# Two global attentions: buffer memsets and weight loads placed in the norm ahead of them, and the wait for the moved tokens placed at the value products

**Profile.** How to read it: one execution, slowest core, us unless ns; L and a number is a source line. 1 busy time by engine, 2 the same in 40 slices (tenths; PEclk the granted TensorE clock), 3 DMA queues, 4 the chain that set the end, 5 groups by cost and what they waited for, 6 DMA issues and landing times. The chain is left out here.

```text
span 2446.7 us, 46128 instructions; the slowest of 8 cores (2437.0 to 2446.7 us)
## 1 busy us (share of the span) xinstructions
PE 2112.7 (86%) x15633; PEld 1316.6 (54%) x15633; DVE 1628.9 (67%) x4046; ACT 1373.5 (56%) x3073; POOL 1145.2 (47%) x1034
## 2 busy tenths in 40 slices
PE   4599999736999999999999999999486996899993
PEld 2477777434555555555555555555145554455542
DVE  4587788454777778787877778785234663677852
ACT  4288888412566666666666666666122552366661
POOL 2111211001799999889999999999202002000000
PEclk9799999756899999999999999999675996699995
DMA  4222222022111212031221212010303000121101
GB/s 154 66 44 42 50 48 48 3 49 61 22 39 53 52 40 66 13 80 26 60 50 40 65 40 59 20 53 17 98 6 68 1 1 15 22 28 29 27 21 26
DMA packets 100801, 104.20 MB, mean 43 GB/s; under 512 B 71140, under 2 KB 89286, under 8 KB 97302
## 3 DMA queue, kind: packets, MB, share of 16 engines
q1 hardware_dynamic: 100566, 101.24, 18.4%
HBM read 44.34 MB, written 26.63 MB: 29 GB/s over the span
## 5 line engine op out<-in xcount | busy, mean ns | idle before, releaser
L1561 DVE TENSOR_REDUCE a_part_max<-a_psM 128x1 f32<-128x448 f32 (+1 forms) x1600 | 982.8, 671 | 308.6 <-PE a_psM L1427 307.8
L1534 ACT ACTIVATE a_prob<-a_psS 128x448 f32<-128x448 f32 (+1 forms) x1800 | 821.8, 540 | 365.3 <-PE a_psS L1441 360.3
L1441 PE MATMUL a_psS<-a_QS,a_KS 97*128 97x448 f32 (+1 forms) x1800 | 675.7, 392 | 10.1 <-DMA a_QS<-a_neg 6.2
L1427 PE MATMUL a_psM<-a_KS,a_QS 96*128 96x448 f32 (+1 forms) x1792 | 661.6, 391 | 26.0 <-DVE a_part_max L1561 13.6
L1335 POOL TENSOR_TENSOR a_sums<-a_sums,a_prob 128x448 f32<-128x448 f32 x448 | 523.0, 1167 | 64.3
L1335 POOL TENSOR_TENSOR a_sums<-a_prob 128x448 f32<-128x448 f32 x448 | 510.8, 1161 | 33.3 <-ACT a_prob L1534 33.3
L1441 PEld LDWEIGHTS a_psS<-a_QS,a_KS 97*128 97x128 f32 x1800 | 339.1, 190 | 267.8 <-ACT a_prob L1534 142.9
L1427 PEld LDWEIGHTS a_psM<-a_KS,a_QS 96*128 96x128 f32 (+1 forms) x1792 | 336.0, 192 | 118.1 <-DVE a_part_max L1561 75.3
L1456 PE MATMUL a_psO<-a_prob,a_V 128*32 128x448 f32 (+1 forms) x3456 | 398.8, 544 | 0.0
L512 ACT ACTIVATE na_S<-na_S,na_low 112x280 f32<-112x280 f32 x448 | 223.4, 524 | 60.8 <-DVE na_low L544 58.3
L446 PE MATMUL na_psT<-ident,na_S 112*100 112x112 f32 (+1 forms) x1344 | 203.4, 264 | 17.2 <-ACT na_probT L500 12.8
(11 more groups left out here) (288 smaller groups left out, 1920.2 us busy)
## 6 DMA issues: line engine op xcount, KB each, us to landing
scratch_a_part<-a_O SPq DMA_DIRECT2D x56, 224.0 KB
a_sides<-scratch_a_part SPq DMA_DIRECT2D x8, 1568.0 KB, 7.6
scratch_na_qk<-np_parts SPq DMA_DIRECT2D x14, 448.0 KB, 2.6
na_QS<-scratch_na_qk SPq DMA_DIRECT2D x64, 98.0 KB
na_KS<-scratch_na_qk SPq DMA_DIRECT2D x64, 98.0 KB
a_KS<-a_k_hi SPq DMA_DIRECT2D x16, 392.0 KB
a_QS<-a_q_hi SPq DMA_DIRECT2D x16, 392.0 KB
scratch_a_den<-a_D SPq DMA_DIRECT2D x224, 1.8 KB
```

The costliest lines, as they stand in the source:

```text
L1427: mm = pe.matmul(psM[0:QC, bank + i, 0:KB], QS[u % qk.bufs][SPLIT_ROWS, QC * c:QC * (c + 1)], KS[u % qk.bufs][SPLIT_ROWS, KB * kb:KB * (kb ...
L1441: pe.matmul(psS[:, n % RING, 0:TB], KS[u % qk.bufs][r, P * c:P * (c + 1)], QS[u % qk.bufs][r, TB * s:TB * (s + 1)], start=True, stop=True) ...
L1534: act.activation(prob[:, n % PROBS, :], psS[:, n % RING, 0:TB], ACT.Exp, scale=scale).then_inc(exp_done, 1)
L1561: dve.tensor_reduce(part_max[0:QC, seg[0] % 2, at:at + len(pairs)], psM[0:QC, bank:bank + len(pairs), 0:KB], AX.X, ALU.max).then_inc(item_ ...
```

**Timings so far.**

| what | us |
|---|---|
| device time, median of 3 | 2444.9 |
| profiled execution: own time / span of the slowest core | 2448.47 / 2446.7 |
| TensorE busy in the span | 2112.7 (86%) |
| a2: norm's last token block written / preparation's first instruction | 574.85 / 578.41 |
| a2: last copy of values starts / attention's first instruction | 603.74 / 604.86 |
| a3: the norm ahead of it writes its last block / next stage's first instruction | 2041.77 / 2042.72 (0.95 later) |
| a3: norm's last token block written / preparation's first instruction | 2060.42 / 2063.99 |
| a3: last copy of values starts / attention's first instruction | 2084.82 / 2093.65 |

**Reference program.**

```python
def _ln_t(v, eps=1e-05):
    m = jnp.mean(v, axis=-1, keepdims=True)
    s = jnp.var(v, axis=-1, keepdims=True)
    return (v - m) / jnp.sqrt(s + eps)
...
    t = t + _L2_attn_ref(_ln_t(t), ...)      # 8 heads of 32
    t = t + _L2_ffn_ref(_ln_t(t), ...)
    t = t + _L3_attn_ref(_ln_t(t), ...)      # 8 heads of 8
    t = t + _L3_ffn_ref(_ln_t(t), ...)
...
        # inside each attention, for batch b and head h
        attn = jnp.einsum('bhnd,bhmd->bhnm', q, k) * scale
        attn = jax.nn.softmax(attn, axis=-1)
        out = jnp.einsum('bhnm,bhmd->bhnd', attn, v)
```

**Change tried.**

`layer_norm` of each attention is given the object `qk` (class `Projected`) as `ex`, and its memsets and loads now run in the norm's block, ahead of the norm's own work on GpSimd and SyncE. The norm's moves into Taug count on a semaphore of `qk`; SyncE no longer waits for them at the norm's end, and TensorE waits for them in the preparation, ahead of the value products. The weights of the values are held in `qk` for the whole attention, and `qk` has semaphores of its own, cleared where the attention's room is given back. The clears cover the same elements as before, in another order.

```diff
@@ -852,7 +852,7 @@
             mm.then_inc(summed, 1)
 
 
-def layer_norm(nc, core, tk, name, src, dst, gain=None, shift=None, onto=False, taug=None, ex=None):
+def layer_norm(nc, core, tk, name, src, dst, gain=None, shift=None, onto=False, taug=None, ex=None, here=None):
 
 
 
@@ -873,6 +873,8 @@
         mean_ready, centred, squared, var_ready, std_done, rec_done, spread_done, scaled, out_done, augmented, ones_set = map(
             sem, ("mean_ready", "centred", "squared", "var_ready", "std_done", "rec_done", "spread_done", "scaled",
                   "out_done", "augmented", "ones_set"))
+
+        augmented = augmented if here is None else here
         xc, sq = (sb(w, [P, NB, TB]) for w in ("xc", "sq"))
         std, rec = (sb(w, [QT, NB, PER]) for w in ("std", "rec"))
         pm, pr = (ctx.enter_context(nc.psum_tensor(f"{name}_{w}", [P, P_BANKS, 512], F32)) for w in ("pm", "pr"))
@@ -964,7 +966,7 @@
             def _(pool):
                 if ex is not None:
                     ex.clear(pool)
-                    pool.wait_ge(ex.cleared, 2)
+                    pool.wait_ge(ex.cleared, ex.clears)
                 pool.memset(taug[C:CA, 0:HALVES * tk.n], 1.0).then_inc(ones_set, 1)
                 if taug.shape[1] > HALVES * tk.n:
 
@@ -980,7 +982,8 @@
                     for h in range(HALVES):
                         at = tk.n * h + TB * j
                         sp.dma_start(taug[0:C, at:at + TB], dst[rows(h), tk.cols(j)]).then_inc(augmented, 16)
-                sp.wait_ge(augmented, 16 * HALVES * NB)
+                if here is None:
+                    sp.wait_ge(augmented, 16 * HALVES * NB)
 
 
 def values_width(hd):
@@ -994,7 +997,11 @@
 class Projected:
 
 
-    def __init__(self, hd, NQ, steps, queries, keys, sb):
+    def __init__(self, nc, ctx, name, hd, NQ, steps, queries, keys, wq, wk, wv, V, sb):
+        held = StageSemaphores(nc, ctx)
+        self.cleared, self.w_here, self.qk_here, self.taug_here = (
+            held(f"{name}w_{what}") for what in ("cleared", "w_here", "qk_here", "taug_here"))
+        self.from_dram, self.V = (wq, wk, wv), V
         self.hd, self.NQ, self.N = hd, NQ, N
         self.per = min(HEADS, P // hd)
         self.rows = self.per * hd
@@ -1012,6 +1019,30 @@
 
         self.blocks = [(x, j, h) for x in (1, 0) for j in range(self.of[x][0].blocks) for h in range(HALVES)]
         self.n_keys = keys[0].blocks * HALVES
+        self.wv = sb("wv", [CA, HEADS * values_width(hd)])
+        self.clears = 3 * self.bufs + 1
+
+    def clear(self, pool):
+
+        n = 0
+        for q, k in zip(self.QS, self.KS):
+            whole = self.hd != COL
+            for x, value in ((q[0:MAX_ROW, 0 if whole else self.NQ:self.QW], 0.0),
+                             (k[0:MAX_ROW + 1, 0 if whole else N:NPAD], 0.0), (k[MAX_ROW:MAX_ROW + 1, 0:N], 1.0)):
+                if n >= 1:
+                    pool.wait_ge(self.cleared, n)
+                pool.memset(x.bitcast(F32), value).then_inc(self.cleared, 1)
+                n += 1
+        pool.wait_ge(self.cleared, n)
+        pool.memset(self.V[:, HEADS * NCH * values_width(self.hd):], 0.0).then_inc(self.cleared, 1)
+
+    def load(self, sp):
+        wq, wk, wv = self.from_dram
+        for half in range(HALVES):
+            for x, wx in enumerate((wq, wk)):
+                sp.dma_start(self.w[rows(half), x, :].rearrange("c (h m) -> c h m", h=HEADS),
+                             wx[:, :, 0:self.hd].rearrange("h c m -> c h m")).then_inc(self.qk_here, 16)
+        sp.dma_start(self.wv[:], wv).then_inc(self.w_here, 16)
 
     def weights(self, g, n):
         x, j, h = self.blocks[n]
@@ -1042,66 +1073,45 @@
 LAYOUTS = 6
 
 
-def prepare_attention(nc, core, name, hd, wq, wk, wv, taug, V, qk):
+def prepare_attention(nc, core, name, hd, taug, V, qk):
 
 
     VN = values_width(hd)
     BANKS = 4
     with ExitStack() as ctx:
         held = StageSemaphores(nc, ctx)
-        w_here, ready, qk_here, cleared, v_cleared = (
-            held(f"{name}_{what}") for what in ("w_here", "ready", "qk_here", "cleared", "v_cleared"))
+        ready = held(f"{name}_ready")
         copied = [held(f"{name}_copied_{e}") for e in ("act", "dve")]
         projected, hi_done, lo_done, laid_out = (held(f"{name}_{what}") for what in ("projected", "hi_done", "lo_done", "laid_out"))
 
         def sb(what, shape, dt=F32):
             return ctx.enter_context(nc.sbuf_tensor(f"{name}_{what}", shape, dt))
-        w = sb("w", [CA, HEADS * VN])
+        w = qk.wv
         ps = ctx.enter_context(nc.psum_tensor(f"{name}_ps", [P, BANKS, 512], F32))
         psJ = ctx.enter_context(nc.psum_tensor(f"{name}_psJ", [P, BANKS, 512], F32))
         block = ctx.enter_context(nc.Block())
         chunks = V[:, 0:HEADS * NCH * VN].rearrange("p (h n d) -> p h n d", h=HEADS, n=NCH)
         NJ = len(qk.blocks)
-        if hd == 32:
-            clears = [(x[0:MAX_ROW, qk.NQ:qk.QW].bitcast(F32), 0.0) for x in qk.QS]
-            clears += [(x[0:MAX_ROW + 1, N:NPAD].bitcast(F32), 0.0) for x in qk.KS]
-        else:
-            clears = [(x[0:MAX_ROW, :].bitcast(F32), 0.0) for x in qk.QS]
-            clears += [(x[0:MAX_ROW + 1, :].bitcast(F32), 0.0) for x in qk.KS]
-        clears += [(x[MAX_ROW:MAX_ROW + 1, 0:N].bitcast(F32), 1.0) for x in qk.KS]
 
         @block.sync
         def _(sp):
-            for half in range(HALVES):
-                for x, wx in enumerate((wq, wk)):
-                    sp.dma_start(qk.w[rows(half), x, :].rearrange("c (h m) -> c h m", h=HEADS),
-                                 wx[:, :, 0:hd].rearrange("h c m -> c h m")).then_inc(qk_here, 16)
-            sp.dma_start(w[:], wv).then_inc(w_here, 16)
-            sp.wait_ge(cleared, len(clears))
+            sp.wait_ge(qk.cleared, qk.clears)
             for x, through in ((1, qk.n_keys), (0, NJ)):
                 sp.wait_ge(lo_done, through)
                 for dst, part in qk.layouts(0, x):
                     sp.dma_start(dst, part).then_inc(laid_out, 16)
             sp.wait_ge(laid_out, 16 * LAYOUTS)
 
-        @block.gpsimd
-        def _(pool):
-            for n, (x, value) in enumerate(clears):
-                if n >= 1:
-                    pool.wait_ge(cleared, n)
-                pool.memset(x, value).then_inc(cleared, 1)
-            pool.wait_ge(cleared, len(clears))
-            pool.memset(V[:, HEADS * NCH * VN:], 0.0).then_inc(v_cleared, 1)
-
         @block.tensor
         def _(pe):
-            pe.wait_ge(qk_here, 16 * 2 * HALVES)
+            pe.wait_ge(qk.qk_here, 16 * 2 * HALVES)
             for n in range(NJ):
                 if n >= BANKS:
                     pe.wait_ge(lo_done, n - BANKS + 1)
                 pe.matmul(psJ[0:qk.rows, n % BANKS, 0:qk.width(n)], qk.weights(0, n), qk.tokens(n),
                           start=True, stop=True).then_inc(projected, 1)
-            pe.wait_ge(w_here, 16)
+            pe.wait_ge(qk.w_here, 16)
+            pe.wait_ge(qk.taug_here, 16 * qk.n_keys)
             for n in range(NCH):
                 if n >= BANKS:
                     pe.wait_ge(copied[n % 2], (n - BANKS) // 2 + 1)
@@ -1776,6 +1786,7 @@
         self.w2s = sb("w2s", [P, G, C])
         self.b2s = sb("b2s", [WR, C])
         self.sel_in = sb("sel_in", [WR, G, P])
+        self.clears = 2
 
     def clear(self, pool):
         pool.memset(self.b2s[:], 0.0).then_inc(self.cleared, 1)
@@ -2146,10 +2157,11 @@
                 def osb(what, shape, dt=F32):
                     return own.enter_context(nc.sbuf_tensor(f"{name}_{what}", shape, dt))
                 V = osb("V", [P, HEADS * NCH * VN + COL])
-                qk = Projected(hd, HALVES * tk.n, 2 if tk is OWN else NB, (tk, T), (ALL, T2), osb)
+                qk = Projected(nc, own, name, hd, HALVES * tk.n, 2 if tk is OWN else NB, (tk, T), (ALL, T2),
+                               d[f"{name}_q"], d[f"{name}_k"], d[f"{name}_v"], V, osb)
                 with nc.sbuf_tensor(f"{name}_Taug", [CA, NPAD], F32) as Taug:
-                    layer_norm(nc, core, ALL, f"{name}_ln", X2, T2, taug=Taug)
-                    prepare_attention(nc, core, f"{name}p", hd, d[f"{name}_q"], d[f"{name}_k"], d[f"{name}_v"], Taug, V, qk)
+                    layer_norm(nc, core, ALL, f"{name}_ln", X2, T2, taug=Taug, ex=qk, here=qk.taug_here)
+                    prepare_attention(nc, core, f"{name}p", hd, Taug, V, qk)
                 attention(nc, core, name, hd, qk, 2 if tk is OWN else NB, V, *room)
             return room[-1]
```

**Estimate beforehand.** The prediction took each short stage to end with whichever engine finishes last. Gains of 6.0 and 10.1 us less 1.0 us made 15.1 us off 2444.9, so 2430 us, range 2425 to 2436.

**Outcome.** Run time went down by 0.82%.

| | ratio to the kernel before, 95% interval | in us, of about 2448 for the kernel before |
|---|---|---|
| changed kernel | 0.9918 [0.9902, 0.9935] | 20 faster (16 to 24) |

A forecast was written before the change was run, and what follows sets the result against it.

The forecast's parts named there:

- the first term: First attention: norm ends when SyncE has issued its moves, TensorE starts about 0.9 us later, so the stage ends 6.0 us earlier.
- The steps: Second attention: clears hold the norm, TensorE starts at 2065.8 instead of 2068.44, layouts 7.2 us later, attention 10.1 us earlier.
- The value products: Second attention's preparation: they take 16.6 us from TensorE's start and end about 2083.3 with stage change, just under attention's start.
- The price of the extra semaphore clearing and barrier: End of each attention: one more semaphore clearing with a barrier costs 0.5 us each, 1.0 us in all.
- The rival: Attentions: one per cent less granted clock adds 21 us, kernel about 2451 us; chance of slower by over 0.2%: 0.02.

**Why the prediction was right.**

The prediction had 15.1 us off: 6.0 in the first attention, 10.1 in the second, and 1.0 back for a longer stage change at the ends of the two attentions. Measured, from the norm's first TensorE instruction to attention's first in the median of the cores, were 6.3 and 9.8 us, and 0.35 us back, 15.8 in sum. The whole kernel came out 20 us faster by its slowest core, with an interval of 16 to 24, and 2431.99 us as the median of all runs; the mean of its eight cores fell by 18.3 us (±1.8, twice the standard error). Some sizes inside the sum were off, and the first term hit in part by luck; both are told below.

**The main cause.** Two things left the chain that ends the preparation, and each is worth about half. The clears of the second attention's buffers, 19.1 us of GpSimd, no longer stand between the projections and the layout copies: with them alone put back, that attention starts 49.6 us after its norm instead of 41.1, and 8.5 of its 9.8 us are lost, nothing in the first. The weights are there when the preparation starts: with the loads alone put back, 5.2 us are lost in the first attention and 3.6 in the second, 8.8 together. (These 8.5 and 8.8 us add up to more than the 16.1 gained, as in the second attention both stand in one chain.) The late wait for the moved tokens gave a third, small part: with the wait alone put back at the norm's end, 1.2 us are lost in the first attention and nothing in the second. With all three put back, both attentions started 48.2 and 51.0 us after their norms, as in the kernel before (47.7 and 50.9), and the mean of the cores was 17.0 us (±1.9) above the changed kernel's.

**First attention.** The step was: the norm ends when SyncE has issued its moves, and TensorE starts about 0.9 us behind, 6.0 us earlier. In the trace of the changed kernel it is so on all cores, 1.0 to 1.2 us behind the issue instead of 0.9. The size hit in part by luck. Core 0, from which the 6.0 was read, ran the norm in 24.1 us in the kernel before, where the median of the cores is 25.7, and in the changed kernel it gained 4.1 us and not 6.0. The difference is TensorE's clock. From the norm's first TensorE instruction to the preparation's, by the granted clock of that stretch (0.50 is 1.2 GHz and 1.00 is 2.4 GHz), the cores took:

| kernel, first attention | cores at 0.50, us | the other cores, us |
|---|---|---|
| before | 25.7 to 25.8 (5 cores) | 24.1 at 0.57 (2 cores), 20.8 at 0.75 |
| changed | 20.0 (4 cores) | 18.1 to 18.5 at 0.59 (4 cores) |
| loads alone put back | 24.2 to 24.5 (7 cores) | 22.6 at 0.58 |
| wait for the landings alone put back | 21.3 (4 cores) | 19.6 to 19.9 at 0.59 (3 cores), 16.3 at 0.81 |

At a clock of 0.50 the gain is 5.8 us, of which the loads are 4.4 and the late wait 1.3. It is the forecast 6.0 less 0.3 for the stage change; the 6.3 between the medians has 0.5 us of clock in it, as four of the eight cores had a higher clock in the changed kernel's execution and three in that of the kernel before. Windows over the norm on cores 0 and 1 of the changed kernel (busy us and instructions of each engine; then the granted clock; share of the DMA engines; GB/s):

```profile
core 0: us, PE busy (x) PEld busy (x) DVE busy (x) ACT busy (x) POOL busy (x), PEclk, DMA share, GB/s
550.00:568.00 18.00, 16.89 (x104) 13.01 (x104) 5.29 (x12) 4.47 (x9) 8.86 (x8) 0.50 0.24 47
...
core 1: us, PE busy (x) PEld busy (x) DVE busy (x) ACT busy (x) POOL busy (x), PEclk, DMA share, GB/s
556.00:574.00 18.00, 14.53 (x106) 11.09 (x106) 5.04 (x12) 4.36 (x9) 8.55 (x7) 0.59 0.30 64
```

Core 0 ran the whole norm at 1.2 GHz and reached its preparation after 20.0 us, core 1 had 2.4 GHz for a part of it and took 18.2 us. Between cores of one execution of one kernel this is up to 1.8 us, more than the whole stage change. The Trainium skill, "TensorE: Matmul & The Clock Gate", section "What's actually happening", states that how many matmuls run before the clock rises varies from run to run. Here it varied between the cores of one execution as well, 0.50 against 0.59 in these windows.

**Second attention.** The steps were: the clears, put ahead of the norm's memsets, let GpSimd end 19.1 us later and hold the norm, so TensorE gains 2.6 us; the layouts leave 7.2 us after TensorE's start; attention gains 10.1 us. Measured: TensorE 2.6 us earlier, the layouts 7.0 us after its start, attention 9.8 us earlier. The missing 0.3 us lies behind the layouts' start: from there to attention the forecast took 10.6 us over from the kernel before, and core 0 of the changed kernel took 11.1 (2054.07 to 2065.15); why is open. That GpSimd holds that norm was tested by itself: with only the first pair of buffers cleared there, TensorE started after 19.9 us instead of 23.1, and attention after 37.9 instead of 41.1.

**The value products** were forecast to end just under the layouts, 16.6 us after TensorE's start. That size was off: they ended 13.9 us after it (2060.95), well ahead of the layouts, and the clock in them was higher: 0.86 in the changed kernel's window from 2053 to 2061, against 0.64 in the window from 2075 to 2085 of the kernel before, core 0 in both. It cost nothing, since the layouts end last. The last copy of values in the changed kernel:

```profile
2060.72 0.23 ACT L1128 ACTIVATE a_V<-a3p_ps 128x72 f32<-128x72 f32 x1 [0.62 <-PE a3p_ps L1118]
```

**The price of the extra semaphore clearing and barrier** was sized at 0.5 us an attention, which no row gave. From the issue of attention's last store to the first issue of the stage behind it the mean of the cores went from 3.67 to 3.81 us in the first attention and from 2.69 to 2.90 us in the second: 0.14 and 0.21 us, a third of the forecast. A second profile of the kernel before has 3.66 and 2.55 us, so the price is known to some 0.15 us only.

**The rival**, a lower granted clock in a tighter sequence, did not come. The median granted clock of a core, over the runs that the ratio uses, was 0.909 in the changed kernel; in the kernel before it was 0.905, in the runs beside the variants. Attention itself, from its first matmul to the last output copied out of PSUM, took 1122.9 us in the first attention before and 1122.1 after, 285.8 and 284.0 us in the second (medians of the cores).

**What stays open.** The ratio gives 20 us and the mean of the cores 18.3 (±1.8), where the stretches give 16.1 less 0.35. The rest of 2.5 to 4 us lies just outside both ranges. The three moved parts don't account for it: put back together they cost 17.0 us (±1.9) in the mean of the cores, where the stretches give 16.7. What is left is the kernel with all three put back against the one before, 1.4 us less (±2.0) by the mean of the cores and 3.9 us less by the ratio, with an interval that holds zero. A second profile of the kernel before spent 2339.0 us outside the two stretches, the first 2342.5, the changed kernel 2340.6. Whether what is left of the change (the held semaphores and weights, the order of the clears) gains a microsecond or two is not settled.

**What to carry to other kernels.**

At a stage's end list, for each engine and for the DMA queue, when it is done, and move work out of a stage only from the chain that ends last. What the same move is worth depends on the others: in the second attention the moved loads were worth at most 1.3 us behind the clears and 3.6 us without them. Work put into an earlier stage must fit under what ends last there: 19.1 us of clears ahead of 2.9 us of memsets, in a norm that otherwise handed over after 19.9 us, cost 3.2 us, while a third of them would have been enough: with one of the three pairs of buffers cleared there and the others in the preparation, nothing of the 3.2 us was lost. Read such terms on all cores rather than on one, and compare cores at the same granted clock, as the clock within the stage made them differ by up to 1.8 us. Where the slowest of eight cores scatters too much to show a part of 3 us, the mean of the cores may show it.

**What the runs showed of the hardware.**

- A memset on GpSimd took time by the elements of a partition, not by the partitions: 2.71 us for 1x3136 and about 2.77 for 97x3200 (5.54 for one of each), 0.75 us for 96x784.
- The clears beside the norm cost VectorE nothing: its subtraction of 128x392 took 0.56 us beside GpSimd's memsets and without them. The Trainium skill, "SBUF — State Buffer", section "Who interferes with whom", states that a VectorE instruction with at most one SBUF input, outside its 2-port modes, does not contend with GpSimd; this one reads one operand from SBUF and one from PSUM, and the trace agrees.
- Another clearing of semaphores with its barrier added 0.14 and 0.21 us to a stage change of 3.67 and 2.69 us.
- Four small weight loads, issued one behind the other on SyncE's queue, held TensorE for 4.4 to 4.6 us from the first issue (core 0, with the loads put back); the fourth was issued 2.3 to 2.5 us before TensorE's start.
- A wait for eight moves to land, put right behind the issue of the last, made the norm of the first attention 1.3 us longer at equal clock (21.3 against 20.0 us).
